# Attention's PSUM banks: two for scores, and two pairs for transposed tiles, each pair copied by one 1024-column instruction

**Trace summary.** How to read it: one execution, slowest core, us unless ns; L and a number is a source line. 1 busy time by engine, 2 the same in 40 slices (tenths; PEclk the granted TensorE clock), 3 DMA queues, 4 the chain that set the end, 5 groups by cost and what they waited for, 6 DMA issues and landing times. The chain is left out here.

```text
span 1198.9 us, 27383 instructions
## 1 busy us (share of the span) xinstructions
PE 1073.0 (89%) x8135; PEld 745.0 (62%) x8143; DVE 987.1 (82%) x3363; ACT 761.1 (63%) x1537; POOL 293.8 (25%) x757
## 2 busy tenths in 40 slices
PE   5898999979999975767777899999999999999997
PEld 3776777759866644434443566666666666666664
DVE  6777777758877655888888899999999999999996
ACT  2444444423355542544443899999999998999996
POOL 1444434432000016234400122222222221222221
PEclk9899899879999985898989899999999999999999
DMA  7411111101022221253224011111111111111110
GB/s 194 126 45 45 46 35 48 53 20 44 26 78 79 83 58 44 87 175 110 86 67 129 24 41 37 43 36 47 42 46 38 34 44 41 50 40 41 37 45 10
DMA packets 79667, 71.12 MB, mean 59 GB/s; under 512 B 11897, under 2 KB 73234, under 8 KB 79522
## 3 DMA queue, kind: packets, MB, share of 16 engines
q1 hardware_dynamic: 75026, 59.92, 16.4%
q0 software_dynamic: 4496, 9.45, 2.7%
HBM read 42.47 MB, written 26.87 MB: 58 GB/s over the span
## 5 line engine op out<-in xcount | busy, mean ns | idle before, releaser
L1851 ACT ACTIVATE pr<-sm,nmx 128x512 f32<-128x512 f32 x512 | 356.3, 722 | 36.7 <-POOL nmx L1896 32.1
L1864 DVE CUSTOM_DVE_ANT_0 sm<-bank,mask 128x512 f32<-128x512 f32 x512 | 341.3, 685 | 32.2 <-PE bank L1801 20.0
L1820 PE MATMUL bank<-ident,pr 128*128 128x128 f32 x2048 | 319.2, 278 | 9.8 <-ACT pr L1851 4.9
L1820 PEld LDWEIGHTS bank<-ident,pr 128*128 128x128 f32 x2048 | 235.3, 141 | 119.9 <-issue 86.8
L1896 POOL TENSOR_SCALAR nmx<-mx 128x1 f32<-128x1 f32 x512 | 107.4, 210 | 472.7 <-DVE mx L1864 399.8
L1801 PE MATMUL bank<-kx,qx 72*128 72x512 bf16 x512 | 196.3, 384 | 3.0 <-PEq L1305 3.0
L1872 DVE COPY y_all<-bank 128x512 f32<-128x512 f32 x256 | 175.8, 687 | 1.6 <-PE bank L1820 1.6
L1833 ACT COPY y_all<-bank 128x512 f32<-128x512 f32 x256 | 146.4, 572 | 6.7 <-PE bank L1820 5.5
L1763 PE MATMUL bank<-y_all,vpad 128*32 128x256 f32 x2048 | 136.8, 385 | 0.9 <-DVE y_all L1872 0.9
L1377 POOL DMA_INDIRECT ffn<-ys_d,slots x64 | 61.5, 961 | 249.0 <-POOLq L998 160.5
L1428 PE MATMUL bank<-ew,x2T 128*128 128x512 f32 x128 | 71.2, 695 | 31.8 <-DVEq L1635 31.8
(11 more groups left out here) (293 smaller groups left out, 1674.0 us busy)
## 6 DMA issues: line engine op xcount, KB each, us to landing
qx<-q_d SPq DMA_DIRECT2D x128, 72.0 KB
kx<-k_d SPq DMA_DIRECT2D x128, 72.0 KB
mask<-mirror_d SPq DMA_DIRECT2D x16, 448.0 KB, 4.9
q_d<-parts SPq DMA_DIRECT2D x40, 128.0 KB
xr<-xs_d SPq DMA_DIRECT2D x72, 64.0 KB, 1.8
ys_d<-yo SPq DMA_DIRECT2D x72, 64.0 KB, 1.7
xs_rows_d<-xs SPq DMA_DIRECT2D x8, 512.0 KB
k_d<-parts SPq DMA_DIRECT2D x24, 128.0 KB
```

The costliest lines, as they stand in the source:

```text
L1820: i = pe.transpose(bank_of(k)[:, kt * P:(kt + 1) * P], pr[:, k % 4, kt * P:(kt + 1) * P], ident[:])
L1851: nc.scalar.activation(pr[:, n % 4], sm[:, n % 4], ACT.Exp, bias=nmx[:, n % 4:n % 4 + 1]).then_inc(D["pr_ok"], 1)
L1864: nc.vector.tensor_tensor_reduce(sm[:, n % 4], banks[n % 3], mask[:, h, first:first + S], 1.0, -3e38, ALU.mult, ALU.max, mx[:, n % 4:n % 4 ...
```

**Starting point.**

| what | value |
|---|---|
| median of 3 runs | 1200.02 us |
| the profiled execution's own time, and its span | 1201.45 us, 1198.9 us |
| transposes of attention, first and last start | 663.9 to 1187.7 us |
| in 800 to 900 us: TensorE, VectorE, ScalarE busy | 98.46, 93.73, 91.58 us |
| granted TensorE clock, 800 to 900 us | 1.00 |
| in 600 to 700 us: TensorE busy, granted clock | 80.80 us, 0.91 |
| VectorE copies of transposed tiles (128x512) | 256, mean 687 ns |
| ScalarE copies of transposed tiles (128x512) | 256, mean 572 ns |
| VectorE masked scores (128x512) | 512, mean 685 ns |
| ScalarE exponentials (128x512) | 512, mean 722 ns |

**Task.**

```python
attn_scores = jnp.einsum('bhqd,bhkd->bhqk', q, k) / jnp.sqrt(jnp.float32(D))
...
attn_scores = attn_scores * decay_mask[None]
attn_probs = jax.nn.softmax(attn_scores, axis=-1)
out = jnp.einsum('bhqk,bhkd->bhqd', attn_probs, v)
out = out.transpose(0, 2, 1, 3).reshape(B, S, H * D)
return jnp.einsum('bse,fe->bsf', out, Wo) + bo
```

**Patch.** Scores go through two banks in turn instead of three: the scores of unit n now wait for the masked scores of unit n - 2. Units 2p and 2p + 1 form pair p, and a pair is transposed into two neighbouring banks; there are two such pairs of banks in turn. One copy of 1024 columns moves a pair out, by ScalarE for even p and by VectorE for odd p. The copy of pair p is issued in step 2p + 4 and waits for the transposes of unit 2p + 1, which TensorE issues in that same step; on VectorE it now stands ahead of the masked scores of its step, where the copy before stood behind them. An extra takes the turn of a pair. The hunks of `turned_back` and of `projected`, the same wait as in `as_rows`, are left out.

```diff
--- before.py
+++ after.py
@@ -1706,22 +1706,30 @@
                            [(64 * b + BACK_AT, "back", b) for b in range(NB)] +
                            [(64 * b + OUT_AT, "out", b) for b in range(NB)])
 
-            def extra_before(k):
-
-                return sum(at <= k for at, _, _ in EXTRA)
+            PAIRS = LAST // 2
+
+            def use_of(p):
+
+                return p + sum(at <= 2 * p for at, _, _ in EXTRA)
+
+            def use_of_extra(x):
+
+                return EXTRA[x][0] // 2 + x
 
             def bank_of(k):
 
-                return banks[3 + (k + extra_before(k)) % 3]
+                return banks[2 + 2 * (use_of(k // 2) % 2) + k % 2]
 
             def bank_of_extra(x):
 
-                return banks[3 + (EXTRA[x][0] + x) % 3]
-
-            def moved_out(m):
-
-                group, j, q = m // 8, m // 2 % 4, m % 2
-                return pT[:, group % 2, j, :, q * P:(q + 1) * P], bank_of(m).rearrange("p (k c) -> p k c", k=NT)
+                return banks[2 + 2 * (use_of_extra(x) % 2)]
+
+            def moved_out(p):
+
+                first = 2 + 2 * (use_of(p) % 2)
+                both = psum[:, first * 512:(first + 2) * 512]
+                return (pT[:, p // 4 % 2, p % 4].rearrange("p k (q c) -> p k q c", q=2),
+                        both.rearrange("p (q k c) -> p k q c", q=2, k=NT))
 
             @block.sync
             def _(sp):
@@ -1740,20 +1748,20 @@
                 def wait_read(use):
 
                     for x, (at, what, i) in enumerate(EXTRA):
-                        if at + x == use:
+                        if use_of_extra(x) == use:
                             pe.wait_ge(D[{"rows": "att_ok", "back": "aT_ok", "out": "x_ok"}[what]], i + 1)
                             return
-                    for m in range(max(0, use - len(EXTRA)), min(use + 1, LAST)):
-                        if m + extra_before(m) == use:
-                            pe.wait_ge(D["by_dve"] if m % 2 else D["by_act"], m // 2 + 1)
+                    for p in range(max(0, use - len(EXTRA)), min(use + 1, PAIRS)):
+                        if use_of(p) == use:
+                            pe.wait_ge(D["by_dve"] if p % 2 else D["by_act"], p // 2 + 1)
 
                 def weighted(group, part):
 
                     b, q = divmod(group, 8)
                     hh, half = q // 2, q % 2
                     if part == 0:
-                        pe.wait_ge(D["by_act"], 4 * group + 4)
-                        pe.wait_ge(D["by_dve"], 4 * group + 4)
+                        pe.wait_ge(D["by_act"], 2 * group + 2)
+                        pe.wait_ge(D["by_dve"], 2 * group + 2)
                         if q == 0:
                             pe.wait_ge(vp_ok, b + 1)
                         if q in (0, 4) and b:
@@ -1768,7 +1776,7 @@
 
                 def as_rows(x, i):
 
-                    wait_read(EXTRA[x][0] + x - 3)
+                    wait_read(use_of_extra(x) - 2)
                     pe.wait_ge(D["pv_ok"], i + 1)
                     for t in range(NT):
                         ins_ = pe.transpose(bank_of_extra(x)[:, t * P:(t + 1) * P], pv[:, i % 2, t * P:(t + 1) * P], ident[:])
...
@@ -1796,9 +1804,9 @@
                         s, qt, h = unit(n)
                         if qt == 0 and s % 4 == 0:
                             pe.wait_ge(qk_in[s % AHEAD // 4], 128 * (s // AHEAD) + 128)
-                        if n >= 3:
-                            pe.wait_ge(D["mx_ok"], n - 2)
-                        pe.matmul(banks[n % 3], qx[:, s % AHEAD, qt * P:(qt + 1) * P], kx[:, s % AHEAD], start=True,
+                        if n >= 2:
+                            pe.wait_ge(D["mx_ok"], n - 1)
+                        pe.matmul(banks[n % 2], qx[:, s % AHEAD, qt * P:(qt + 1) * P], kx[:, s % AHEAD], start=True,
                                   stop=True).then_inc(D["s_ps"], 1)
                     for part, at in enumerate(PV_AT):
                         if n % 8 == at % 8 and 0 <= (n - at) // 8 < GROUPS:
@@ -1812,9 +1820,9 @@
                         if at == k and what == "out":
                             projected(x, i)
                     if 0 <= k < LAST:
-                        use = k + extra_before(k)
-                        if use >= 3:
-                            wait_read(use - 3)
+                        use = use_of(k // 2)
+                        if k % 2 == 0 and use >= 2:
+                            wait_read(use - 2)
                         pe.wait_ge(D["pr_ok"], k + 1)
                         for kt in range(NT):
                             i = pe.transpose(bank_of(k)[:, kt * P:(kt + 1) * P], pr[:, k % 4, kt * P:(kt + 1) * P], ident[:])
@@ -1824,12 +1832,12 @@
             def _(act):
                 nc.scalar.preload_act_table(ACT.Exp)
                 for n in range(LAST + LATE):
-                    m = n - BACK
-                    if 0 <= m < LAST and m % 2 == 0:
-                        act.wait_ge(D["t_ps"], m + 1)
-                        if m >= 16:
-                            act.wait_ge(D["pv_ps"], m // 8 - 1)
-                        into, of = moved_out(m)
+                    p, rest = divmod(n - BACK - 1, 2)
+                    if rest == 0 and 0 <= p < PAIRS and p % 2 == 0:
+                        act.wait_ge(D["t_ps"], 2 * p + 2)
+                        if p >= 8:
+                            act.wait_ge(D["pv_ps"], p // 4 - 1)
+                        into, of = moved_out(p)
                         nc.scalar.copy(into, of).then_inc(D["by_act"], 1)
                     for x, (at, what, i) in enumerate(EXTRA):
                         if what == "back" and n == at + BACK:
@@ -1854,6 +1862,13 @@
             @block.vector
             def _(dve):
                 for n in range(LAST + LATE):
+                    p, rest = divmod(n - BACK - 1, 2)
+                    if rest == 0 and 0 <= p < PAIRS and p % 2:
+                        dve.wait_ge(D["t_ps"], 2 * p + 2)
+                        if p >= 8:
+                            dve.wait_ge(D["pv_ps"], p // 4 - 1)
+                        into, of = moved_out(p)
+                        nc.vector.tensor_copy(into, of).then_inc(D["by_dve"], 1)
                     if n < LAST:
                         s, qt, h = unit(n)
                         dve.wait_ge(D["s_ps"], n + 1)
@@ -1861,15 +1876,8 @@
                             dve.wait_ge(D["pr_ok"], n - 3)
                         dve.sem_inc(gap, 1)
                         first = (NT - 1 - qt) * P
-                        nc.vector.tensor_tensor_reduce(sm[:, n % 4], banks[n % 3], mask[:, h, first:first + S], 1.0, -3e38,
+                        nc.vector.tensor_tensor_reduce(sm[:, n % 4], banks[n % 2], mask[:, h, first:first + S], 1.0, -3e38,
                                                        ALU.mult, ALU.max, mx[:, n % 4:n % 4 + 1]).then_inc(D["mx_ok"], 1)
-                    m = n - BACK
-                    if 0 <= m < LAST and m % 2:
-                        dve.wait_ge(D["t_ps"], m + 1)
-                        if m >= 16:
-                            dve.wait_ge(D["pv_ps"], m // 8 - 1)
-                        into, of = moved_out(m)
-                        nc.vector.tensor_copy(into, of).then_inc(D["by_dve"], 1)
                     for x, (at, what, i) in enumerate(EXTRA):
                         if what == "rows" and n == at + BACK:
                             dve.wait_ge(D["rows_ps"], i + 1)
```

**Forecast.** TensorE bounded attention before; the change adds a closed loop over VectorE. 1200 + 156 (rounds) + 10 (start, end, extras) = 1366 us, with part of the clock's fall 1378 us, range 1335 to 1430 us.

**Outcome.** Slower: a run takes 12.7% more time than it did.

The changed kernel takes 1351.54 us (median of 4 runs, 1349.82 to 1353.14) against 1199.58 us: a ratio of 1.1267, 95% interval 1.1247 to 1.1287. The loss of 152 us lies in attention. Its transposes now start between 663.0 and 1337.0 us, 674 us, where they took 524 us.

The account below looks back on a forecast made before the run.

Parts of the forecast that it names:

- TensorE bounds attention, so cheaper copies bring nothing: Attention before the change: chain almost wholly on TensorE, 3.83 us for four units; instructions are saved on engines that don't bound.
- more on ScalarE, as was forecast: Merged copies in attention: a pair costs VectorE somewhat under 1.20 us, and ScalarE saves more than VectorE, without need.
- The way to the other side: Attention: VectorE and ScalarE set the pace, the copy never waits, saved fixed costs bring about 1190 us; chance of faster 0.03.
- A closed loop of 5.3 us: copy 1.15, maximum 0.70, two waits 0.15, TensorE 3.13, last matmul 0.2: Attention, TensorE and VectorE: four units take 5.3 us; 128 rounds take 680 us where 524 us were.
- Most extras fit into the idle time, about 10 us for them and the ends: Attention: TensorE's idle time takes in most extras; start, end and extras add about 10 us.
- Part of the clock's fall may come back: 12 us on top: Attention: clock, 0.91 where TensorE was 81% busy, may partly fall again from 1.00; raises 1366 to 1378 us.

**Why the prediction was right.**

**The main cause.** The loss comes from a loop between TensorE and VectorE that each round of four units has to go through once: transposes of a pair, VectorE's 1.15 us copy of both its banks, the masked scores that stand behind that copy, and the scores two units on, which two score banks in place of three make wait for those masked scores. The trace of the changed kernel shows the loop closed at 5.22 us a round, where the kernel before took 3.83 us on TensorE alone. 128 rounds of 5.22 us are 668 us of the 674 us that attention's transposes took. With the copies alone put back, 512 columns each and behind the masked scores, the kernel took 1253.75 us: 98 of 152 us were the long copies and their place. With the third score bank restored as well, and one bank in place of two for the weighted values, it took 1221.74 us.

**TensorE bounds attention, so cheaper copies bring nothing.** This agrees with the traces: before, the chain of waits stayed almost wholly on TensorE, 98.46% busy in 800 to 900 us; the copies fell by 19 us of busy time each on VectorE and ScalarE (not more on ScalarE, as was forecast), and the time rose. That cheaper copies bring nothing by themselves was not tried without the loop. The way to the other side, 1190 us if the long copy never waited, fell: VectorE's copies waited for TensorE all 128 times, 1.25 us each. The Trainium skill, "VectorE: DVE Perf Modes", section on the TRN2 errata, prices a VectorE copy out of PSUM at 120 cycles plus one for each element, at 0.96 GHz: an estimate by that page of 658 and 1192 ns for 512 and 1024 columns. The traces agree within 5%: 687 and 1224 ns.

**A closed loop of 5.3 us: copy 1.15, maximum 0.70, two waits 0.15, TensorE 3.13, last matmul 0.2.** Right, with each piece met to about 0.1 us: from the copy's start to the masked scores 1.15 us, from there to TensorE's next scores 0.74 us (predicted 0.85, waits included), from there to the next copy 3.33 us (predicted 3.33). The forecast had 680 us for 128 rounds where 5.22 us make 668 us: 12 us too much.

**Most extras fit into the idle time, about 10 us for them and the ends.** Right: 674 us less 668 us leaves 6 us.

**Part of the clock's fall may come back: 12 us on top.** This term missed. TensorE was 79.60% busy in 800 to 900 us and the granted clock stayed at 1.00, while in 600 to 700 us, ahead of most of attention, it was 73.79% busy at 0.91, and in the kernel before 80.80% busy at 0.91. So the busy shares of these stretches don't order their clocks. This term, the 12 us of the rounds and the 4 us of the extras are the distance from 1378 to 1351.5 us, to within 2 us.

**What the prediction left out.** It treated one loop as the whole of the loss. That is so for the time of the changed kernel, but not for what undoing a part of it gives back. With VectorE's copy put behind the masked scores alone the kernel took 1320.91 us, because masked scores that wait for their own scores then stood in the loop (4.91 us a round). With the third score bank alone it took 1309.36 us, because the transposes then waited for the exponentials. With both it still took 1276.44 us; moving the banks out in halves there gave 1221.74 us. The parts nearly add: third bank 42 to 45 us with long copies and 32 with halves (two banks alone, in the kernel before, cost 41), order 31 to 33, halves in place of pairs 55 with three score banks and 67 with two.

The Trainium skill, "Perfetto Trace Analysis", section "Optimizing Scalar/DVE Operations", says: "If Scalar/Vector aren't saturated, but are causing bubbles on other engines, breaking up instructions may allow work to be completed sooner." The runs agree: with VectorE's copy behind the masked scores and the changed kernel's banks, halves in place of pairs brought 1320.91 down to 1253.75 us; with pairs VectorE was busy for 381.61 of 500 us.

**What stays open.** That the long copies still cost 55 us with three score banks and the order restored is measured; how these split is not. The transposes there waited 32.4 us for exponentials and 22.3 us for VectorE's copy to empty a pair of banks, each time right behind one of the 32 extra pieces that take a pair's turn. With halves these waits were 2.2 and 11.6 us. Neither way was tried by itself, as by a longer lead between scores and transposes. The changed kernel with halves (1253.75 us) is 13 us above two score banks alone (1240.22 us). Their rounds take the same 4.38 us, and behind extra pieces the transposes stood idle 11.6 us with two turns of pairs, where with three single banks they did not; that this makes most of the 13 us is read from the two traces.

**What to carry to other kernels.**

An engine that isn't the bottleneck still sets the pace when one of its instructions lies in a round trip with the bottleneck: add up that round trip, instruction by instruction, and set it against the bottleneck's own work in as many units; here 5.22 against 3.83 us. Before merging two copies into one, ask what stands behind the copy in the same queue and how many buffers are left to cover its full length; a merged copy saves a little of the queue (0.05 us here) and delays what stands behind it by nearly twice as much at once, 1.15 us in place of 0.60. When a buffer is given up and an instruction is moved in one change, undoing either alone may give back less than it seems, since the next longest loop is close beneath, here 4.91 us beside 5.22.

**What was not expected of the hardware.**

The granted clock stayed at 1.00 (2.4 GHz) in every 100 us from 700 to 1300 us of the changed kernel, where TensorE stood idle for 1.18 to 1.27 us once in each round of the stretch shown, 900 to 912 us, and was 79 to 80% busy overall.

A merged copy saves much less in a full queue than its own duration says: two copies of 512 columns last 2 x 687 ns and one of 1024 lasts 1224 ns, 150 ns less; but in VectorE's queue 0.60 us became 1.14 us (906.05 to 907.19 with the copy behind the masked scores), so 0.06 us less.
